# A fifth of eight key blocks goes to the DMA transposes, and the exponentials move a head ahead

## The chip, the cores and the metric

The kernel runs on one core of a Trainium2 chip. The metric is the device time of one execution in microseconds (us): 2887.59 us is the median of three runs before the change (2884.25 to 2888.34). The engines named below are TensorE (PE; its weight loads are shown apart as PEld), VectorE (DVE), ScalarE (ACT), GpSimd (POOL), and SyncE (SP), which here only issues DMAs.

## The reference

Two graph layers over 4096 nodes with 256 features. The first is an attention with 8 heads of 64 features, masked by a dense 4096 x 4096 adjacency matrix; the second is a normalised neighbour sum. Each ends in a residual sum and a layer norm. The change concerns the first alone.

```python
adj = jnp.maximum(adjacency_matrix, eye)
q = jnp.einsum('nd,hdk->hnk', node_matrix, Wqs)
k = jnp.einsum('nd,hdk->hnk', node_matrix, Wks)
v = jnp.einsum('nd,hdk->hnk', node_matrix, Wvs)
scores = jnp.einsum('hqk,hmk->hqm', q, k) * kd ** (-0.5)
scores = scores + IDENTITY_BIAS * eye - MASK_VAL * (1.0 - adj)
att = jax.nn.softmax(scores, axis=-1)
return jnp.einsum('hqm,hmk,hko->qo', att, v, Wo)
```

## The kernel before

The 4096 query rows are 32 tiles of 128. A tile goes through the 8 heads, so the attention is 256 steps "one head of one tile", called head steps here, numbered h = 0 to 7 in a tile. In one head step there is a row of 4096 scores for each of the 128 queries, held as float32 in `prob` (two buffers, for even and odd heads) and treated in four chunks of 1024 keys (c = 0 to 3) or eight blocks of 512 (s = 0 to 7).

For one head the work is:

- PE computes the scores (`scores`, L567): 16 matmuls of 512 columns, since queries are split into a high and a low float16 part.
- DVE adds the mask, takes the maximum and writes `prob` (`add_mask`, L982), once per chunk.
- ACT takes the exponential in place with the row sum (`exps`, L791), once per chunk.
- The probabilities have to be transposed before they can be multiplied with the values. Chunks 0 and 1 (blocks 0 to 3) are turned by PE (`turn`, L587, 16 transposes of 128 x 128 in float32); from each block ACT takes the high float16 part out of PSUM (`high`, L803) and DVE the rest (`low`, L994).
- Chunks 2 and 3 (blocks 4 to 7) are turned by DMA, which needs 16-bit data: the high plane of chunk 3 is made by POOL (`plane_high`, L476), that of chunk 2 by ACT (L798), both low planes by POOL (`plane_low`, L482). SP issues four DMA transposes for a head (`cross_high` L321, `cross_low` L325), two for each chunk, into `crossT`.
- PE multiplies with the values: 32 matmuls of 128 columns from `probT` (`values`, L598) and 32 from `crossT` (`cross_values`, L607), all into one PSUM tile `av_ps`. ACT and DVE scale the result (`take_low` L809, `keep_head` L1009).

Every engine's program is written out by hand as a function `slot(t, h)` for each head step. In it the stages of three heads stand side by side: g is the head of this step, g1 the next and g2 the one after. Each engine runs its own list in order, and they meet only in counting semaphores. SP's list holds also the loads: the adjacency in pieces of 512 KB (`next_piece`, L267), the diagonal block (L270), the tile of x (`next_x`, L334), and the queries of the next tile (`next_q`, two high and two low loads at once, L288) in steps 4 and 6. POOL turns the pieces into the mask (`write_mask`, L462) in steps 5 and 6. Steps 0 and 1 of a tile hold also the output projection of the tile before (`turn_att`, `project`).

Of the kernel before, what the change touches and what calls it, by code (L numbers as in the profile page):

```python
# [5 lines left out]
P = 128  # L6
# [15 lines left out]
def gnn_two_layers(nc, x, adj, Wks, Wqs, Wvs, Wo, W_neigh, b_neigh, W_self, b_self, out):  # L22
# [37 lines left out]
    with ExitStack() as ctx:  # L60
# [13 lines left out]
        probT = sb("probT", [P, NPT, BS, 2, P], F16)  # L74
# [6 lines left out]
        diag_bias = sb("diag_bias", [P, P], F32)  # L81
# [19 lines left out]

        vflat = vstack[:, :, :, :].rearrange("p h t k -> p (h t k)")
# [16 lines left out]
        attT = wflat[:, H // 2 * D + H * KD:H // 2 * D + 2 * H * KD]  # L119

# [48 lines left out]
        def bank_of(s):  # L169
            return turn_ps[s % 3]  # L170
# [36 lines left out]
        crossed = [sem(f"crossed_{i}") for i in range(2)]  # L207
        pool_step, mask_ready = sem("pool_step"), sem("mask_ready")
# [42 lines left out]
        def _(sp):  # L251
# [57 lines left out]
            def next_piece(t, c):  # L309

                if c == 3:
                    wait_apart(sp, mask_ready, t * NC + 1)
                else:
                    wait_apart(sp, mask_ready, (t - 1) * NC + (4 if c == 0 else c + 1))
                load_piece(t, c)
# [24 lines left out]
            def slot(t, h):  # L340
                g1, h1, _ = head(t, h, 1)
                g2, _, _ = head(t, h, 2)
# [25 lines left out]
                if live(g2):  # L368
                    cross_high(g2, 1)

            next_piece(1, 0)
            for h in (H - 2, H - 1):
                slot(-1, h)
# [11 lines left out]
            for i in range(2):  # L385
                sp.wait_ge(crossed[i], 32 * (T * H - 1))
            for i, (w, b) in enumerate(((W_self, b_self), (W_neigh, b_neigh))):
# [45 lines left out]
        def _(pool):  # L433
# [7 lines left out]
            def mask_diagonal(t):  # L441
# [5 lines left out]
                pool.tensor_scalar(diag_bias[:, :], diag_mask[:, :], IDENTITY_BIAS, None, ALU.max  # L447
                                   ).then_inc(diag_step, 1)
                wait_apart(pool, diag_step, 6 * t + 2)
                pool.tensor_tensor(diag_bias[:, :], diag_bias[:, :], ident[:, :], ALU.mult).then_inc(diag_step, 1)  # L450
# [3 lines left out]
                pool.tensor_tensor(diag_mask[:, :], diag_mask[:, :], diag_bias[:, :], ALU.add  # L454
# [30 lines left out]
            mask_diagonal(0)  # L485
# [727 lines left out]
```

## Time and profile before

| | |
|---|---|
| median of three runs | 2887.59 us |
| the profiled execution | 2883.65 us |
| its span | 2881.9 us |
| PE busy | 2846.1 us, 99% |
| ACT busy | 2285.3 us, 79% |
| DVE busy | 2260.5 us, 78% |
| POOL busy | 1561.1 us, 54% |
| SP's DMA queue, share of 16 engines | 73.3% |

Busy is the time in which an engine executes, and its share is of the whole span, over stages with different limits: first the keys and values (to about 190 us), then the attention (to about 2525 us), then the second layer. SP has no busy time in this table, since issuing a DMA is not counted as work; how long each issue occupies it stands in the order of time. A DMA's landing time runs from its issue to its semaphore.

### The profile page before, as it was taken

How to read it: one execution, taken by the hardware profiler on the slowest of the kernel's cores; microseconds unless marked ns; L12 is line 12 of the kernel's file. 1: busy time of each engine (PE TensorE's matmuls, PEld its weight loads, DVE VectorE, ACT ScalarE, POOL GpSimd, SP SyncE). 2: the span in 40 equal slices, each digit the busy share in tenths (PEclk: the TensorE clock that was granted, in tenths of full speed). 3: DMA queues.
4: the chain of work that ended last, by engine and by line, in shares of the span. 5: the costliest groups of instructions: out<-in, count | busy, mean ns of one | idle time of the engine just before them, and what ended most of it. 6: DMA issues, size and time to landing. Idle time of an engine off the chain costs nothing.

```text
span 2881.9 us, 82413 instructions
## 1 busy us (share of the span) xinstructions
PE 2846.1 (99%) x27656; PEld 2092.6 (73%) x27656; DVE 2260.5 (78%) x4807; ACT 2285.3 (79%) x3970; POOL 1561.1 (54%) x1094
## 2 busy tenths in 40 slices
PE   8999999999999999999999999999999999999999
PEld 4447777777777777777777777777777777745555
DVE  2358888888888888888888888888888888845555
ACT  3258888888888888888888888888888888846564
POOL 0016666666666666666666666666666666500000
PEclk9999999999999999999999999999999999999999
DMA  6628877777777777777777777777777777755674
GB/s 199 153 51 152 153 157 156 158 154 157 156 156 157 157 156 155 157 156 157 155 157 155 156 156 157 156 156 155 155 156 156 157 156 158 125 188 201 263 258 153
DMA packets 1210881, 462.95 MB, mean 161 GB/s; under 512 B 1162448, under 2 KB 1188304, under 8 KB 1204688
## 3 DMA queue, kind: packets, MB, share of 16 engines
q1 hardware_dynamic: 1210832, 462.33, 73.3%
q8 instruction: 27, 0.44, 0.1%
q14 instruction: 22, 0.18, 0.0%
HBM read 168.56 MB, written 16.78 MB: 64 GB/s over the span
## 4 chain that ended last, share of the span: by engine, by line
PE 93%; SPq 2%; DMA 2%; ACT 1%; POOL 1%; issue 1%; DVE 0%; POOLq 0%; DVEq 0%; ACTq 0%
PE banks L567 29%; PE banks L598 15%; PE banks L607 15%; PE banks L587 14%; PE banks L734 8%; PE banks L542 4%; PE banks L723 2%; PE banks L702 2%; PE banks L624 2%; PE banks L551 1%; SPq L325 1%; DMA flank<-in_adj_dram 1%; SPq L321 1%; POOL prob L482 1%; PE banks L616 0%
## 5 line engine op out<-in xcount | busy, mean ns | idle before, releaser
L982 DVE CUSTOM_DVE_ANT_0 prob<-banks,addmask 128x1024 f32<-128x1024 f32 x1024 | 1245.1, 1218 | 277.7 <-PE banks L567 171.4
L791 ACT ACTIVATE prob<-prob,neg_max 128x1024 f32<-128x1024 f32 x1024 | 1168.5, 1153 | 12.0 <-DVE neg_max L989 12.0
L482 POOL TENSOR_TENSOR prob<-prob,flank 128x1024 f16<-128x1024 f32 x512 | 1095.9, 2140 | 127.1 <-ACT flank L798 89.8
L994 DVE TENSOR_TENSOR probT<-banks,probT 128x512 f16<-128x512 f32 x1024 | 675.5, 681 | 31.5 <-ACT probT L803 31.4
L476 POOL CAST flank<-prob 128x1024 f16<-128x1024 f32 x256 | 265.4, 1037 | 750.6 <-ACT prob L791 747.2
L567 PE MATMUL banks<-kstack,q_hi 128*128 128x512 f16 x2048 | 609.3, 379 | 4.7 <-DVE chunk_max L982 2.7
L567 PE MATMUL banks<-kstack,q_lo 128*128 128x512 f16 x2048 | 609.2, 379 | 0.0
L598 PEld LDWEIGHTS banks<-vstack,probT 128*128 128x128 f16 x8192 | 509.7, 98 | 126.0 <-issue 10.8
L598 PE MATMUL banks<-vstack,probT 128*128 128x128 f16 x8192 | 582.7, 219 | 2.3 <-DVE probT L994 1.9
L803 ACT ACTIVATE probT<-banks 128x512 f16<-128x512 f32 x1024 | 555.2, 597 | 33.4 <-PE banks L587 1.0
L607 PE MATMUL banks<-vstack,crossT 128*128 128x128 f16 x8192 | 541.0, 219 | 4.5 <-DMA crossT<-prob 4.4
L607 PEld LDWEIGHTS banks<-vstack,crossT 128*128 128x128 f16 x8192 | 500.0, 98 | 58.6 <-DMA crossT<-prob 6.1
L587 PE MATMUL banks<-ident,prob 128*128 128x128 f32 x4096 | 533.9, 273 | 1.5 <-ACT prob L791 1.5
L587 PEld LDWEIGHTS banks<-ident,prob 128*128 128x128 f32 x4096 | 438.6, 140 | 1.9 <-ACT prob L791 1.7
L567 PEld LDWEIGHTS banks<-kstack,q_lo 128*128 128x128 f16 x2048 | 200.4, 98 | 241.6
L798 ACT ACTIVATE flank<-prob 128x1024 f16<-128x1024 f32 x256 | 271.6, 1061 | 2.0 <-DMA crossT<-prob 1.9
L809 ACT ACTIVATE row_low<-banks,inv_sum 128x64 f32<-128x64 f32 x256 | 80.4, 314 | 243.0 <-PE banks L598 243.0
L734 PE MATMUL banks<-vstack 128*128 128x512 f16 x1024 | 241.2, 379 | 0.0
L567 PEld LDWEIGHTS banks<-kstack,q_hi 128*128 128x128 f16 x2048 | 177.5, 98 | 74.3 <-DVE chunk_max L982 12.4
L791 ACT ACTIVATION_READ_ACCUMULATOR prob<-prob,neg_max 128x1 f32 x1024 | 208.9, 204 | 0.0
L734 PEld LDWEIGHTS banks<-vstack 128*128 128x128 f16 x1024 | 95.0, 98 | 91.6
L462 POOL TENSOR_SCALAR addmask<-flank 128x1024 f32<-128x1024 f32 x128 | 133.0, 1046 | 33.7 <-DMA flank<-in_adj_dram 23.5
(83 smaller groups left out, 1618.1 us busy)
## 6 DMA issues: line engine op xcount, KB each, us to landing
flank<-in_adj_dram SPq DMA_DIRECT2D x128, 512.0 KB, 4.3
addmask<-in_adj_dram SPq DMA_DIRECT2D x16, 2048.0 KB, 7.7
flank<-in_adj_dram SPq DMA_DIRECT2D x16, 2048.0 KB, 9.3
q_planes<-vstack SPq DMA_DIRECT2D x8, 1024.0 KB, 5.8
q_hi<-q_planes SPq DMA_DIRECT2D x128, 64.0 KB, 2.4
q_lo<-q_planes SPq DMA_DIRECT2D x128, 64.0 KB, 2.3
kstack<-vstack SPq DMA_DIRECT2D x16, 512.0 KB, 8.1
crossT<-flank SPq DMA_TRANSPOSE x512, 3.3
```

The source lines that it names most:

```text
L476: pool.tensor_copy(high_plane[:, 1, :], prob[:, h % 2, 3 * CHUNK:N]).then_inc(plane_high_ready[1], 1)
L482: pool.tensor_tensor(low_plane(h, i), prob[:, h % 2, first:first + CHUNK], high_plane[:, i, :], ALU.subtract).then_inc(plane_low_ready[i], 1)
L567: mm = pe.matmul(score_ps[c % 2][:, b, :], q[:, h, :], kstack[:, h, c * CHUNK + b * SUB:c * CHUNK + (b + 1) * SUB], start=(part == 0), sto ...
L587: mm = pe.transpose(bank_of(s)[:, b * P:(b + 1) * P], prob[:, h % 2, m * P:(m + 1) * P], ident[:, :])
L598: mm = pe.matmul(av_ps, probT[:, s % NPT, b, part, :], vstack[:, h, s * BS + b, :], start=(s == 0 and b == 0 and part == 0), stop=(s == 2 ...
L607: mm = pe.matmul(av_ps, crossT[:, i, part, b, :], vstack[:, h, CROSS[i] * CB + b, :], start=False, stop=False)
L734: mm = pe.matmul(banks[:, 4 + i, :], adjT[i][:, m * P:(m + 1) * P], gsplit[:, m].rearrange("p s d -> p (s d)"), start=(m == 0), stop=(m == ...
L791: act.activation(cols, cols, ACT.Exp, bias=neg_max[:, h % 2:h % 2 + 1], accum_out=chunk_sum[:, h % 2, c:c + 1]).then_inc(exp_ready, 1)
L798: act.activation(high_plane[:, 0, :], prob[:, h % 2, 2 * CHUNK:3 * CHUNK], ACT.Copy).then_inc(plane_high_ready[0], 1)
L803: act.activation(probT[:, s % NPT, :, 0, :], bank_of(s).rearrange("p (b q) -> p b q", b=BS), ACT.Copy).then_inc(hi_ready, 1)
L982: dve.tensor_tensor_reduce(prob[:, h % 2, cols], score_ps[c % 2].rearrange("p b n -> p (b n)"), addmask[:, cols], 1.0, LOWEST, ALU.add, AL ...
L994: dve.tensor_tensor(probT[:, s % NPT, :, 1, :], bank_of(s).rearrange("p (b q) -> p b q", b=BS), probT[:, s % NPT, :, 0, :], ALU.subtract). ...
```

## The change

PE transposes three blocks of a head instead of four (`TURNED = (0, 2, 3)`), and block 1 (`HALF`), half of chunk 0, is turned by a fifth DMA transpose. For it ACT writes a high plane of 512 columns and POOL a low one, both into the second half of chunk 3 of `prob`, which is free once POOL has read chunk 3; one DMA transpose moves both planes (1024 float16 columns, as each of the other four) into `halfT`, and PE takes its 8 value matmuls from there (`half_values`). The number of value matmuls stays 64 a head.

The orders of all engines change with it. ACT takes all four exponentials of head g1 in step g, where before it took two of g1 and two of g. `probT` has a buffer for each turned block. POOL writes the mask of chunk 1 in step 6 instead of 5. SP issues all five transposes of a head in one step and a piece's load between them in step 5.

```diff
-    NPE = NS // 2
+    TURNED = (0, 2, 3)
+    NPE = len(TURNED)
     CROSS = (2, 3)
+    HALF = 1
-    NPT = 3
-    NAV = NPE + len(CROSS)
-    EXP_COUNT = {3: 1, 0: 2, 2: 3, 1: 4}
+    NAV = NPE + len(CROSS) + 1
+    EXP_COUNT = {3: 1, 2: 2, 0: 3, 1: 4}
+    MASK_COUNT = {0: 1, 2: 2, 1: 3, 3: 4}
...
+        def half_planes(h):
+            return prob[:, h % 2, N - SUB:N].bitcast(F16).rearrange("p (s n) -> p s n", s=2)
...
+            def cross_half(g, h):
+                wait_apart(sp, half_low_ready, g + 1)
+                if later(g, 1):
+                    wait_apart(sp, av_done, g * NAV)
+                sp.dma_start_transpose(halfT[:, :, :, :].rearrange("p s b q -> p (s b) q"),
+                                       half_planes(h).rearrange("p s n -> p (s n)")).then_inc(half_crossed, 16)
...
                 if live(g1):
+                    cross_high(g1, 1)
                     cross_low(g1, h1, 1)
+                if h == 5 and more:
+                    next_piece(t + 1, 3)
+                if live(g1):
                     cross_high(g1, 0)
                     cross_low(g1, h1, 0)
-                if h == 5 and more:
-                    next_piece(t + 1, 3)
+                    cross_half(g1, h1)
...
-                if live(g2):
-                    cross_high(g2, 1)
...
+            def half_low(g, h):
+                wait_apart(pool, half_high_ready, g + 1)
+                planes = half_planes(h)
+                pool.tensor_tensor(planes[:, 1, :], prob[:, h % 2, HALF * SUB:(HALF + 1) * SUB], planes[:, 0, :],
+                                   ALU.subtract).then_inc(half_low_ready, 1)
...
+            def half_values(g, h):
+                pe.wait_ge(half_crossed, 16 * (g + 1))
+                for b in range(BS):
+                    for part in range(2):
+                        mm = pe.matmul(av_ps, halfT[:, part, b, :], vstack[:, h, HALF * BS + b, :],
+                                       start=False, stop=(b == BS - 1 and part == 1))
+                mm.then_inc(av_done, 1)
...
+            def plane_half(g, h):
+                act.wait_ge(exp_ready, g * NC + EXP_COUNT[0])
+                act.wait_ge(plane_low_ready[1], g + 1)
+                act.activation(half_planes(h)[:, 0, :], prob[:, h % 2, HALF * SUB:(HALF + 1) * SUB], ACT.Copy
+                               ).then_inc(half_high_ready, 1)
```

Where instructions moved, for the two engines the prediction speaks of most. On SP, in the loop over tiles, the end of step h = 4 and step h = 5, first before the change (L321 and L325 are the high and low transposes, L288 the queries, L267 a piece):

```order
L325 DMA_TRANSPOSE crossT<-prob 128x8x128 [waits plane_low_ready_0]
...
L334 DMA y_tile<-in_x_dram 128x256
...
L288 DMA q_hi<-q_planes 64x4x128 x2
...
L288 DMA q_lo<-q_planes 64x4x128 x2
...
L321 DMA_TRANSPOSE crossT<-flank 128x8x128 [waits av_done]
L325 DMA_TRANSPOSE crossT<-prob 128x8x128 [waits plane_low_ready_1]
...
L321 DMA_TRANSPOSE crossT<-flank 128x8x128 [waits av_done]
L325 DMA_TRANSPOSE crossT<-prob 128x8x128 [waits plane_low_ready_0]
...
L267 DMA flank<-in_adj_dram 128x1024
```

And the same place after it, with the names' lines shifted by 12 to 19 (L343 is the new transpose):

```order
L337 DMA_TRANSPOSE crossT<-prob 128x8x128 [waits plane_low_ready_0]
...
L343 DMA_TRANSPOSE halfT<-prob 128x8x128 [waits av_done]
...
L353 DMA y_tile<-in_x_dram 128x256
...
L300 DMA q_hi<-q_planes 64x4x128 x2
...
L300 DMA q_lo<-q_planes 64x4x128 x2
...
L333 DMA_TRANSPOSE crossT<-flank 128x8x128 [waits av_done]
L337 DMA_TRANSPOSE crossT<-prob 128x8x128 [waits plane_low_ready_1]
...
L279 DMA flank<-in_adj_dram 128x1024
...
L333 DMA_TRANSPOSE crossT<-flank 128x8x128 [waits av_done]
L337 DMA_TRANSPOSE crossT<-prob 128x8x128 [waits plane_low_ready_0]
```

The new transpose stands ahead of the loads of step 4, and the piece, which came behind both chunks' transposes, now stands ahead of chunk 2's.

On PE, one head step before (L587 turns, L567 scores, L598 and L607 values):

```order
L587 MATMUL banks<-ident,prob 128x128 x12
L567 MATMUL banks<-kstack,q_hi 128x512 x2
L567 MATMUL banks<-kstack,q_lo 128x512 x2
L567 MATMUL banks<-kstack,q_hi 128x512 x2
L567 MATMUL banks<-kstack,q_lo 128x512 x2
L598 MATMUL banks<-vstack,probT 128x128 x8
L587 MATMUL banks<-ident,prob 128x128 x4
L607 MATMUL banks<-vstack,crossT 128x128 x16
...
L607 MATMUL banks<-vstack,crossT 128x128 x16
```

and after (L615 turns, L597 scores, L626, L643 and the new L635 values):

```order
L615 MATMUL banks<-ident,prob 128x128 x8
...
L615 MATMUL banks<-ident,prob 128x128 x4
L626 MATMUL banks<-vstack,probT 128x128 x8
L643 MATMUL banks<-vstack,crossT 128x128 x16
L597 MATMUL banks<-kstack,q_hi 128x512 x2
L597 MATMUL banks<-kstack,q_lo 128x512 x2
L626 MATMUL banks<-vstack,probT 128x128 x8
L643 MATMUL banks<-vstack,crossT 128x128 x16
L597 MATMUL banks<-kstack,q_hi 128x512 x2
L597 MATMUL banks<-kstack,q_lo 128x512 x2
L626 MATMUL banks<-vstack,probT 128x128 x8
L635 MATMUL banks<-vstack,halfT 128x128 x8
```

The turns shrink from 16 to 12, and chunk 2's values (the second L643) stand ahead of the last scores and of 16 other value matmuls.

On ACT the order is now `take_low`, `high`, the exponential of chunk 3, `high`, that of chunk 2, `high`, the copy of chunk 2 (which waits until the transposes of chunk 2 of the head before have landed), the exponentials of chunks 0 and 1, and the new half plane.

## Rows read from the trace of the kernel before

**Rows 1.** The page: busy time and share of the span of each engine.
```profile
PE 2846.1 (99%) x27656; PEld 2092.6 (73%) x27656; DVE 2260.5 (78%) x4807; ACT 2285.3 (79%) x3970; POOL 1561.1 (54%) x1094
```

**Rows 2.** The page: the chain that ended last, by engine.
```profile
PE 93%; SPq 2%; DMA 2%; ACT 1%; POOL 1%; issue 1%; DVE 0%; POOLq 0%; DVEq 0%; ACTq 0%
```

**Rows 3.** Waits of PE: line, what it waited for, us in all, times, longest.
```profile
PE banks L607 <- DMA crossT<-prob: 4.4, 4, 2.4
```

**Rows 4.** Busy us of each engine in a stretch, PE's clock, DMA share, GB/s.
```profile
400.00:800.00 400.00, 399.97 (x4299) 313.97 (x4297) 346.28 (x729) 350.02 (x627) 270.80 (x189) 1.00 0.79 158
```

**Rows 5.** The chain in order of time: start us, us, what.
```profile
1191.96 1.31 PE banks L587 x12
1193.28 1.73 PE banks L567 x8
1195.89 0.89 PE banks L607 x16
...
1200.75 1.31 PE banks L587 x12
```

**Rows 6.** The page's costliest groups: busy us, mean ns of one, idle before.
```profile
L791 ACT ACTIVATE prob<-prob,neg_max 128x1024 f32<-128x1024 f32 x1024 | 1168.5, 1153 | 12.0 <-DVE neg_max L989 12.0
L482 POOL TENSOR_TENSOR prob<-prob,flank 128x1024 f16<-128x1024 f32 x512 | 1095.9, 2140 | 127.1 <-ACT flank L798 89.8
L994 DVE TENSOR_TENSOR probT<-banks,probT 128x512 f16<-128x512 f32 x1024 | 675.5, 681 | 31.5 <-ACT probT L803 31.4
...
L803 ACT ACTIVATE probT<-banks 128x512 f16<-128x512 f32 x1024 | 555.2, 597 | 33.4 <-PE banks L587 1.0
...
L798 ACT ACTIVATE flank<-prob 128x1024 f16<-128x1024 f32 x256 | 271.6, 1061 | 2.0 <-DMA crossT<-prob 1.9
```

**Rows 7.** Order of time: chunk 3's values, then SP's next high transpose.
```profile
1186.84 0.99 PEld L607 LDWEIGHTS banks<-vstack,crossT 128*128 128x128 f16 x16
...
1188.08 1.24 SPq L321 DMA_TRANSPOSE crossT<-flank  x1
```

**Rows 8.** Order of time, SP alone: start us, us it takes SP.
```profile
1192.76 1.29 SPq L325 DMA_TRANSPOSE crossT<-prob  x1
1194.37 0.34 SPq L334 DMA_DIRECT2D y_tile<-in_x_dram  x1
1195.01 1.40 SPq L288 DMA_DIRECT2D q_hi<-q_planes  x2
1196.60 1.29 SPq L288 DMA_DIRECT2D q_lo<-q_planes  x2
1198.20 1.27 SPq L321 DMA_TRANSPOSE crossT<-flank  x1
1199.57 1.28 SPq L325 DMA_TRANSPOSE crossT<-prob  x1
1201.06 1.23 SPq L321 DMA_TRANSPOSE crossT<-flank  x1
1202.38 1.29 SPq L325 DMA_TRANSPOSE crossT<-prob  x1
...
1220.74 1.28 SPq L325 DMA_TRANSPOSE crossT<-prob  x1
1222.34 0.35 SPq L267 DMA_DIRECT2D flank<-in_adj_dram  x1
1223.24 1.26 SPq L321 DMA_TRANSPOSE crossT<-flank  x1
```

**Rows 9.** Landing of all transposes, then of the one issued at 1223.24.
```profile
DMA to landing us min/median/max: 3.0/3.2/5.4
...
DMA to landing us min/median/max: 4.5/4.5/4.5
```

**Rows 10.** As rows 4: transposes back to back, then one alone.
```profile
1199.50:1200.50 1.00, 1.00 (x17) 0.88 (x16) 0.73 (x3) 0.45 (x2) 1.00 (x2) 1.00 1.11 210
...
1213.00:1215.00 2.00, 2.00 (x31) 1.83 (x30) 2.00 (x6) 2.00 (x5) 1.84 (x2) 1.00 0.71 137
```

More of the change, by code:

```diff
@@ L493, in slot @@
                 if h == 4 and more:
-                    mask_diagonal(t + 1)
+                    mask_diagonal(t + 1, diag_bias)
                 if live(g1):
                     plane_high(g1, h1)
-                    plane_low(g1, h1, 1)
                 if h == 5 and more:
                     write_mask(t + 1, 0, diagonal)
+                if h == 6 and more:
+                    write_mask(t + 1, 1, diagonal)
+                if live(g1):
+                    plane_low(g1, h1, 1)
                 if h == 6 and more:
@@ L570, in scores, with turn @@
                 mm.then_inc(scores_ready, 1)
-            def turn(g, h, t, s):
-                if s % 2 == 0:
-                    pe.wait_ge(exp_ready, g * NC + EXP_COUNT[s // 2])
-                if s == 3:
-                    pe.wait_ge(lo_ready, g * NPE + 1)
-                elif s == 0 and later(g, 1):
-                    pe.wait_ge(lo_ready, g * NPE)
-                elif s == 1 and h == 1 and later(t, 1):
+            def turn(g, h, t, k):
+                s = TURNED[k]
+                pe.wait_ge(exp_ready, g * NC + EXP_COUNT[s // 2])
+                if k == 1 and h == 1 and later(t, 1):
@@ L582, in turn @@
                     pe.wait_ge(attT_ready, t)
-                elif s == 2 and h == 2 and later(t, 1):
+                elif k == 2 and h == 2 and later(t, 1):
                     pe.wait_ge(y_added, t)
+                elif later(g, 1):
+                    pe.wait_ge(lo_ready, (g - 1) * NPE + k + 1)
                 for b in range(BS):
                     m = s * BS + b
-                    mm = pe.transpose(bank_of(s)[:, b * P:(b + 1) * P], prob[:, h % 2, m * P:(m + 1) * P],
+                    mm = pe.transpose(bank_of(k)[:, b * P:(b + 1) * P], prob[:, h % 2, m * P:(m + 1) * P],
@@ L658, in slot @@
                 if live(g):
-                    values(g, h, 3)
+                    values(g, h, 2)
+                    half_values(g, h)
             for h in (H - 2, H - 1):
@@ L819, in slot @@
                 g1, h1, _ = head(t, h, 1)
-                if live(g):
-                    exps(g, h, 2)
-                if live(gb):
-                    high(gb, 3)
-                if h == 1 and later(t, 1):
-                    take_turned(t - 1)
-                if live(g):
-                    plane_high(g, h)
-                    exps(g, h, 1)
                 if live(gb):
@@ L832, in slot @@
                     high(g, 0)
+                if live(g1):
+                    exps(g1, h1, 3)
+                if live(g):
                     high(g, 1)
+                if live(g1):
+                    exps(g1, h1, 2)
+                if live(g):
                     high(g, 2)
                 if live(g1):
-                    exps(g1, h1, 3)
+                    plane_high(g1, h1)
                     exps(g1, h1, 0)
+                    exps(g1, h1, 1)
+                if h == 0 and later(t, 1):
+                    take_turned(t - 1)
+                if live(g1):
+                    plane_half(g1, h1)
             slot(-1, H - 1)
@@ L1040, in slot @@
                 if live(g):
[L1041 removed]
+                    low(g, 2)
                 if h == 2 and later(t, 1):
```

102 lines of the change are left out of this document (51 added, 51 removed).

## The prediction

> **What bounds the kernel now.** I read the busy times first. PE is busy for 99% of the span, the next engine for 79% [rows 1], and the chain that ended last lies on PE for 93% [rows 2]. PE's waits say how tight this is: the largest one inside the attention is 4.4 us in four waits, for a DMA transpose [rows 3]. So in the attention nobody makes PE wait, and it runs at a granted clock of 1.00 [rows 4]. The chain in order of time gives the length of a head step: from 1191.96 to 1200.75, 8.79 us. It also gives the parts: 12 turns 1.31, so 0.44 for 4; 8 score matmuls 1.73; 16 value matmuls 0.89 [rows 5]. The other engines are not far behind. In 400 us, which is 400 / 9.06 = 44 steps (32 tiles of 8 in the 2320 us or so of the attention, 72.5 a tile with the projection), ACT is busy 350.0, or 7.9 us a step, DVE 7.8, POOL 6.1, and the DMA engines 0.79 of the time [rows 4]. The last view to read is SP's own order of time, since SP has no busy share on the page: one transpose holds it for about 1.3 us, and the next follows 1.32 to 1.49 after the start of the last [rows 8]. That is 5.6 us of each step now, beside the loads.
>
> **PE.** Four turns of 0.44 go from every head step, and the value matmuls stay 64. A step becomes 8.79 - 0.44 = 8.35 us, and over 256 steps PE does 112.6 us less. If nobody made PE wait, this would be the gain.
>
> **ACT, DVE and POOL.** ACT loses a `high` (0.60) and gets a copy of 512 columns from SBUF, which no row shows; it lies between half the copy of 1024 columns, 0.53, and the whole, 1.06 [rows 6]. I take 0.53, nearest to the `high` of equal size. ACT then stays at 7.9 of 8.35, with the copy at 1.06 at 8.4. DVE loses 0.68 and has 7.1. POOL gets half a low plane, 1.07 (at most a whole one, 2.14), and has 7.2 to 8.3. With the values taken all three fit beside PE: I cost them at nothing, and their cover is PE's 8.35. The exponentials a head ahead remove a wait that PE hardly had [rows 3]; what they cost is the start: before its first turn PE waits for two more exponentials, 2 x 1.15 = 2.3 us, once. The mask of chunk 1 in step 6 delays DVE's second chunk by less than 1 us, and the scores that need its buffer stand 2.5 us later.
>
> **SP, where the cover is thin.** Five transposes a step take SP 1.37 + 1.49 + 1.32 + 1.49 + 1.49 = 7.2 us of 8.35 (the fifth counted as another high one, since it also has two waits) [rows 8]. 1.2 is left. The queries add 1.59 + 1.60 = 3.2 in steps 4 and 6, the tile of x 0.64 + 0.12, each of four pieces 1.60 + 0.90 - 1.49 = 1.0, the diagonal and the store about as much. Over a tile this is 57.3 + 6.4 + 0.8 + 6 = 70.5 us of SP, against 8 x 8.35 + 2.2 = 69.0 us of PE (2.2: the projection, 72.5 - 8 x 8.79). So SP cannot keep up with a PE that never waits, and the loads come in a burst.
>
> Follow the burst, in us from the first turn of step 4. PE's order puts chunk 3's values at 3.50 (turns 0.88, scores 1.73, turns 0.44, values 0.45) and chunk 2's at 5.70 (0.89 + 0.86 + 0.45 later). SP may issue its first transpose 1.24 after chunk 3's values began [rows 7], at 4.74. Then 6.11, 7.60, 8.92, the fifth at 10.41, x at 12.02, queries at 12.66, and the first transpose of step 5 only at 15.85. Its low one is at 17.22, the piece at 18.82, chunk 2's high one at 19.72 and its low one at 21.04. It lands 3.2 later [rows 9], at 24.24. Step 6 began at 16.70, so this is 7.54 in step 6, where PE wants it at 5.70: **a wait of 1.84**. The piece adds to it. A transpose issued 0.90 behind a piece landed after 4.5 instead of 3.2 [rows 8, 9], and chunk 2's high one stands exactly so. The low one follows it by 1.32, and may be late by 0 to 1.1: the wait is 1.8 to 2.9.
>
> Two smaller waits follow. With the landing at up to 8.6 of step 6, ACT's copy of the next chunk 2 begins there, and two exponentials stand behind it: 8.6 + 0.95 + 2.3 = 11.9, against a turn of step 7 at 11.25 + 0.44, so 0.2 to 0.4. And the fifth transpose of step 6 is held by that late exponential, the half plane and POOL's low one (11.9 + 0.53 + 1.07 and the signals between): issued at 13.8, then queries 1.6 + 3.2, then 1.37 + 1.49 + 1.32 and 3.2 to land, 26.0. Steps 6 and 7 took 11.25 + 8.75, so this is 6.0 in step 0 of the next tile against 5.70: 0.3. In steps 0 and 1 PE has 2.2 more to do, and the backlog is gone. Per tile the sum is 2.4 (all low) to 3.6 (all high). I take the middle, 3.0, since rows bear out both ends. It occurs for the 31 tiles which load a next tile's queries: 93 us.
>
> **The sum.** 2883.65 - 112.6 + 2.3 + 93 = 2866.4 us for the profiled execution. The median of the runs is 3.9 above the profiled one, so **2870 us**. With 2.4 a tile it is 2851, with 3.6 it is 2889.
>
> **DMA engines.** A transpose alone keeps the 16 engines 0.71 x 2.0 = 1.42 us busy by their packets, and back to back the share reads 1.11, so one needs 1.3 us [rows 10]. Now 0.79 x 9.06 = 7.2 a step; with a fifth 8.6, against 1.11 x 8.6 (a step with waits and projection) = 9.5. They are 90% full, and landing times can only grow.
>
> A rule speaks here. The stretch back to back shows 210 GB/s [rows 10]. The Trainium skill, Advanced Engine Details and Errata, section "X-Bar Transpose (TRN2)", has these transposes as fast as regular DMAs, 350 to 400 GB/s. This trace does not agree; by that rule the 256 KB would move in about 0.7 us, an estimate from that page, the piece would delay the transposes less, and the sum would lean to 2851.
>
> **Rivals.** First, the queue hides it: PE never waits for SP in step 6. The gain is then whole but for 0 to 0.5 a tile: 2887.6 - 112.6 + 2.3 = 2777, up to 2793. For it speaks that before the change the same bursts of queries cost PE nothing [rows 3]; against it, that SP then had 8.79 - 5.6 = 3.2 to spare in each step where it now has 1.2, and that the 1.84 rests on issue times alone. 0.2.
>
> Second, slower: the DMA queue's landing times grow. The mechanism is that of the burst, in steps 6 and 0, where each us of landing is a us of PE's wait. It decides at 112.6 / 31 = 3.6 a tile, which is the upper end of my own sum. With 0.5 us more in each of the two steps the waits are 3.6 + 1.0 = 4.6: 2777 + 31 x 4.6 = 2920. For it speak the maximum landing of 5.4 [rows 9] and engines 90% full; against it, that the median landing is 3.2 at a share of 0.79. 0.2.
>
> Third, ACT becomes the bound: if the half plane costs 1.06, ACT needs 8.4 a step and its waits for the end of the values come on top, some 0.1 to 0.3 x 256 = 25 to 75 us above the whole gain, partly in the same time as the waits for SP: 2802 to 2875. The row of the same width from PSUM, 0.60, speaks against it. 0.1.
>
> My forecast, waits of 2.4 to 3.6 a tile, has 0.5 and its own range is 2850 to 2890.
>
> **Chances.** A measurement of this kernel can tell 0.2%, or 5.8 us, from no change: 2881.8 to 2893.4. Of the forecast's 0.5, waits above 3.35 fall in it, 0.13, and 0.02 above it. Faster: 0.35 + 0.2 + 0.09 = 0.64. Same: 0.13. Slower: 0.23. The range reaches down into the first rival's upper reach, and up to the second's price: 2790 to 2920.
>
> **What would show it.** Right: PE waits for `crossT` before chunk 2's values in step 6 of each tile, 2 to 3 us each, and hardly elsewhere; turns 12 a step; SP issuing without a gap from step 4 to step 7; steps 2 to 4 at 8.35. The DMA share rises from 0.79 to about 0.95. The first rival: steps of 8.35 throughout, SP with gaps. The second: landing times with a median above 3.7 and PE's waits in step 0 as well. The third: ACT busy above 8.2 a step, and PE waiting for exponentials in every step. I am wrong altogether if a step without loads is not 8.35, since the whole gain rests on it.

## The result: slower by 5.6%, and the profile after

The changed kernel takes 3045.8 us (median of 4, 3036.3 to 3064.8) against 2886.1 of the kernel before (median of 4): a ratio of 1.056, interval 1.054 to 1.058. The prediction was 2870 us, so it is wrong by 176 us and in sign. The profiled execution took 3048.5 us.

The page of the changed kernel (busy time and share of the span; the instruction queue; the chain by engine):

```profile
PE 2822.4 (93%) x26632; PEld 2023.9 (66%) x26632; DVE 2107.9 (69%) x4551; ACT 2297.8 (75%) x3970; POOL 1849.0 (61%) x1350
...
q1 hardware_dynamic: 1481168, 529.47, 86.1%
q8 instruction: 125, 2.05, 0.3%
...
PE 57%; SPq 17%; DMA 9%; issue 9%; POOL 5%; ACT 3%; POOLq 0%; DVE 0%; ACTq 0%; DVEq 0%
```

Against [rows 1, 2]: PE executes 1024 matmuls less, as counted on, but is busy for 93% of a longer span, not 99%, and its part of the chain falls from 93% to 57%. SP's queue, the DMAs and "issue" have taken 35%. The line that I had no eye for is q8: 125 transfers of instructions, 16 KB each. The page of the kernel before has this line with 27:

```profile
q8 instruction: 27, 0.44, 0.1%
```

PE's waits in the changed kernel (us in total, times, longest):

```profile
PE banks L643 <- DMA crossT<-prob: 113.7, 68, 5.1
PE banks L615 <- issue: 35.4, 11, 3.7
PE banks L597 <- DMA q_lo<-q_planes: 22.1, 29, 1.2
PE banks L597 <- issue: 14.3, 10, 1.8
```

The first row is the wait that was predicted, at the line of the values from DMA blocks; it was 4.4 us before [rows 3]. "issue" is PE waiting for nothing that a semaphore or DMA explains. The third row is PE waiting for the next tile's queries.

Three tiles of the changed kernel by stretch (columns as in [rows 4]):

```profile
1197.00:1282.00 85.00, 73.45 (x757) 55.75 (x758) 58.09 (x124) 64.12 (x115) 57.80 (x42) 0.98 0.98 167
1459.70:1534.70 75.00, 71.13 (x752) 54.68 (x749) 57.76 (x125) 63.96 (x114) 57.92 (x43) 0.98 0.91 179
754.50:829.10 74.60, 70.28 (x751) 53.57 (x749) 58.09 (x125) 63.20 (x114) 57.84 (x43) 1.00 0.92 180
```

All do the same work, but one takes 10 us more. The stretch 1215.5 to 1300.1 has 9 instruction transfers on q8, the stretch 1459.7 to 1534.7 has none. Counted tile by tile (from one tile's projection to the next), 12 tiles of 31 have none and a median of 74.8 us. The first and the last two have some as PE enters and leaves its loop, as in the kernel before. The other 16 have 4 to 9, and a mean of 80.4. In the kernel before, no tile in the middle of the loop has any, and the median of these 28 is 72.45.

PE's loop runs 30 times, so it returns to its first instruction 29 times. 11 of these returns bring 9 transfers each (99 of the 125), and these are the 11 waits for "issue" at L615 above. Such a return is called a refetch below. One refetch touches two tiles of the count by projections, since the projection stands in step 1.

The end of one disturbed tile and the start of the next, PE in order of time (start us, us, then in brackets the idle time before it and its cause):

```profile
1264.29 1.78 PE L643 MATMUL banks<-vstack,crossT 128*128 128x128 f16 x16 [3.85 <-DMA crossT<-prob]
1265.86 1.06 PE L597 MATMUL banks<-kstack,q_hi 128*128 128x512 f16 x2
1266.72 1.06 PE L597 MATMUL banks<-kstack,q_lo 128*128 128x512 f16 x2
...
1269.49 0.59 PE L597 MATMUL banks<-kstack,q_hi 128*128 128x512 f16 x2
...
1280.73 1.26 PE L615 MATMUL banks<-ident,prob 128*128 128x128 f32 x8 [3.62 <-issue]
...
1284.28 0.61 PE L597 MATMUL banks<-kstack,q_lo 128*128 128x512 f16 x1 [1.00 <-issue]
```

Three costs stand under each other. First the predicted wait before chunk 2's values of step 6, 3.85 us here. Then, right behind that wait, the same matmuls take 1.06 for two instead of 0.59: the granted clock is at its lower level, 1.2 GHz. Then, at the first instruction of the loop's next pass, 3.62 us of "issue", and 1.00 a little later. The clock by stretch:

```profile
1264.00:1268.00 4.00, 3.71 (x26) 2.59 (x27) 1.23 (x2) 3.73 (x6) 2.13 (x1) 0.57 1.02 199
1268.00:1272.00 4.00, 4.00 (x41) 3.08 (x39) 3.54 (x9) 3.18 (x7) 1.93 (x2) 1.00 0.83 160
```

The mean of 0.57 in the first 4 us is almost wholly the lower level; the second stretch is whole. One such stretch lasts 3.4 us, in which PE does 1.7 us less work.

Quiet steps are as predicted. PE's first turns of three of them:

```profile
1219.02 1.04 PE L615 MATMUL banks<-ident,prob 128*128 128x128 f32 x8
...
1227.37 1.04 PE L615 MATMUL banks<-ident,prob 128*128 128x128 f32 x8
...
1235.71 1.04 PE L615 MATMUL banks<-ident,prob 128*128 128x128 f32 x8
```

8.35 and 8.34 us apart. SP around the wait of step 6:

```profile
1253.53 1.26 SPq L333 DMA_TRANSPOSE crossT<-flank  x1
1254.90 1.27 SPq L337 DMA_TRANSPOSE crossT<-prob  x1
1256.49 0.36 SPq L279 DMA_DIRECT2D flank<-in_adj_dram  x1
1257.07 1.25 SPq L333 DMA_TRANSPOSE crossT<-flank  x1
1258.44 2.26 SPq L337 DMA_TRANSPOSE crossT<-prob  x1
1261.05 1.97 SPq L343 DMA_TRANSPOSE halfT<-prob  x1
```

The order is the one worked out in the prediction, but behind the piece the issues take 2.26 and 1.97 us instead of the 1.29 and 1.3 of [rows 8]. Over the whole execution (ns, min/median/max) such an issue takes:

```profile
L337 SPq DMA_TRANSPOSE crossT<-prob x512: 1231/1280/2978, 201.8 to 2678.7; - x171
```

The chain has the low transpose of 1258.44 landing after 5.8:

```profile
1258.44 5.80 DMA crossT<-prob
1264.29 1.78 PE banks L643 x16
```

Of the page's costliest groups, ACT's copy of chunk 2 and the two new operations (columns as in [rows 6]):

```profile
L830 ACT ACTIVATE flank<-prob 128x1024 f16<-128x1024 f32 x256 | 270.9, 1058 | 254.0 <-DMA crossT<-prob 253.4
...
L509 POOL TENSOR_TENSOR prob<-prob 128x512 f16<-128x512 f32 x256 | 297.2, 1161 | 125.9 <-ACT prob L837 125.2
...
L837 ACT ACTIVATE prob<-prob 128x512 f16<-128x512 f32 x256 | 159.0, 621 | 0.0
```

ACT's half plane takes 0.62, POOL's half 1.16. ACT waits 253 us for transposes to land, and PE's waits for ACT are still small (2.8 us in all at L615).

### The profile page after: what moved, and what is told of

It is laid out like the page before. It is cut to its first block, busy times and chain, and to the rows that moved or that the text cites. A ratio compares the mean times of both kernels' runs of the same rounds, so it can differ in the third digit from the quotient of the medians.

```text
span 3046.8 us, 84547 instructions
## 1 busy us (share of the span) xinstructions
PE 2822.4 (93%) x26632; PEld 2023.9 (66%) x26632; DVE 2107.9 (69%) x4551; ACT 2297.8 (75%) x3970; POOL 1849.0 (61%) x1350
## 3 DMA queue, kind: packets, MB, share of 16 engines
q8 instruction: 125, 2.05, 0.3%
## 4 chain that ended last, share of the span: by engine, by line
PE 57%; SPq 17%; DMA 9%; issue 9%; POOL 5%; ACT 3%; POOLq 0%; DVE 0%; ACTq 0%; DVEq 0%
PE banks L597 16%; PE banks L643 8%; DMA crossT<-prob 8%; PE banks L766 7%; PE banks L626 6%; PE banks L615 6%; SPq L333 5%; SPq L337 5%; PE banks L572 4%; POOL prob L503 3%; SPq L300 2%; PE banks L635 2%; PE banks L755 2%; PE banks L660 2%; SPq L343 2%
## 5 line engine op out<-in xcount | busy, mean ns | idle before, releaser
L503 POOL TENSOR_TENSOR prob<-prob,flank 128x1024 f16<-128x1024 f32 x512 | 1088.8, 2139 | 110.5 <-ACT flank L830 80.4
L643 PE MATMUL banks<-vstack,crossT 128*128 128x128 f16 x8192 | 552.6, 221 | 115.1 <-DMA crossT<-prob 113.7
L597 PE MATMUL banks<-kstack,q_hi 128*128 128x512 f16 x2048 | 624.9, 387 | 25.0 <-DMA q_lo<-q_planes 22.1
L597 PE MATMUL banks<-kstack,q_lo 128*128 128x512 f16 x2048 | 628.0, 388 | 14.3 <-issue 14.3
L643 PEld LDWEIGHTS banks<-vstack,crossT 128*128 128x128 f16 x8192 | 484.7, 99 | 129.9 <-DMA crossT<-prob 129.3
L1042 DVE TENSOR_TENSOR probT<-banks,probT 128x512 f16<-128x512 f32 x768 | 524.1, 683 | 56.2 <-ACT probT L842 47.6
L842 ACT ACTIVATE probT<-banks 128x512 f16<-128x512 f32 x768 | 453.3, 591 | 87.9 <-PE banks L615 66.6
L626 PEld LDWEIGHTS banks<-vstack,probT 128*128 128x128 f16 x6144 | 417.0, 99 | 132.8 <-issue 12.9
L626 PE MATMUL banks<-vstack,probT 128*128 128x128 f16 x6144 | 478.4, 222 | 1.8 <-DVE probT L1042 1.8
L615 PE MATMUL banks<-ident,prob 128*128 128x128 f32 x3072 | 434.3, 276 | 41.6 <-issue 35.4
L615 PEld LDWEIGHTS banks<-ident,prob 128*128 128x128 f32 x3072 | 351.6, 142 | 103.4 <-issue 42.7
L597 PEld LDWEIGHTS banks<-kstack,q_lo 128*128 128x128 f16 x2048 | 203.9, 100 | 272.1 <-issue 38.9
L509 POOL TENSOR_TENSOR prob<-prob 128x512 f16<-128x512 f32 x256 | 297.2, 1161 | 125.9 <-ACT prob L837 125.2
L597 PEld LDWEIGHTS banks<-kstack,q_hi 128*128 128x128 f16 x2048 | 181.4, 99 | 103.4 <-issue 22.7
L635 PE MATMUL banks<-vstack,halfT 128*128 128x128 f16 x2048 | 160.9, 223 | 0.0
L837 ACT ACTIVATE prob<-prob 128x512 f16<-128x512 f32 x256 | 159.0, 621 | 0.0
```

The source lines that it names most:

```text
L503: pool.tensor_tensor(low_plane(h, i), prob[:, h % 2, first:first + CHUNK], high_plane[:, i, :], ALU.subtract).then_inc(plane_low_ready[i], 1)
L509: pool.tensor_tensor(planes[:, 1, :], prob[:, h % 2, HALF * SUB:(HALF + 1) * SUB], planes[:, 0, :], ALU.subtract).then_inc(half_low_ready, 1)
L597: mm = pe.matmul(score_ps[c % 2][:, b, :], q[:, h, :], kstack[:, h, c * CHUNK + b * SUB:c * CHUNK + (b + 1) * SUB], start=(part == 0), sto ...
L615: mm = pe.transpose(bank_of(k)[:, b * P:(b + 1) * P], prob[:, h % 2, m * P:(m + 1) * P], ident[:, :])
L626: mm = pe.matmul(av_ps, probT[:, k, b, part, :], vstack[:, h, TURNED[k] * BS + b, :], start=(k == 0 and b == 0 and part == 0), stop=False)
L643: mm = pe.matmul(av_ps, crossT[:, i, part, b, :], vstack[:, h, CROSS[i] * CB + b, :], start=False, stop=False)
```

## The experiments

**The orders alone.** Block 1 is turned by PE again, so the transposes are four per head; the new orders and the exponentials a head ahead stay.

```
-    TURNED = (0, 2, 3)
+    TURNED = (0, 1, 2, 3)
...
                     values(g, h, 2)
-                    half_values(g, h)
+                    values(g, h, 3)
```

> The new orders and the exponentials a head ahead, but block 1 is again turned by TensorE and there is no fifth DMA transpose. Theory (the loads and the fifth transpose overfill SyncE's list, and PE waits behind it): SyncE has 5.6 us a head step as before the change, so 2880 to 2900 us, PE's waits under 0.5 us a tile, granted clock 1.00, no instruction fetches inside the loop. Rival (the new orders themselves cost the time): 2950 us or more, with the same waits before chunk 2's values as in the changed kernel.

Measured 2911.2 us (2909.7 to 2912.8), ratio 1.009, interval 1.007 to 1.010: 11 above the theory's range and far below the rival's 2950. q8 has 27 transfers, a tile is 73.4 us. One of its tiles, and its largest wait:

```profile
1000.00:1073.40 73.40, 72.51 (x779) 56.80 (x777) 64.02 (x133) 62.81 (x114) 48.63 (x35) 1.00 0.78 155
```

```profile
PE banks L622 <- DMA crossT<-prob: 22.6, 32, 2.0
```

The orders are a small part of the loss, 24 us, of which 18 are PE's wait for transposes that now stand later (22.6 in all, 4.4 before [rows 3]). Between this kernel and the changed one lie the other 135, but they are not all the fifth transpose's own: the runs below show that 87 of them are refetches.

**Queries spread.** The eight loads of the next tile's queries go out in pairs in steps 2, 3, 6 and 0.

```
...
-                if h == 4 and more:
-                    next_q(t, 0)
-                if h == 6 and more:
-                    next_q(t, 1)
+                if h == 2 and more:
+                    next_q(t, 0, (0,))
+                if h == 3 and more:
+                    next_q(t, 0, (1,))
+                if h == 6 and more:
+                    next_q(t, 1, (0,))
+                if h == 0 and later(t, 1):
+                    next_q(t - 1, 1, (1,))
```

> The changed kernel with the four query loads of steps 4 and 6 spread in pairs over steps 2, 3, 6 and 0; the same DMAs, the same bytes. Theory (the burst of loads on SyncE): the wait of 3 us before chunk 2's values in step 6 falls below 2 us, the clock does not halve, a tile takes 71 to 73 us instead of 74.8, in all 2850 to 2930 us depending on how many tiles still fetch instructions. Rival (the 16 DMA engines are full, whoever issues when): 3000 us or more.

Measured 3050.5 us, from 3007 to 3084 (the profiled execution is the 3007). The total missed the theory's range and lies in the rival's, but for another reason than the rival's: q8 has 116 transfers, that is, 10 returns of the loop refetch. The 13 tiles without any take 73.1 against 74.8, have no stretch at the lower clock, and wait 1.6 us at most: about the effect that was expected (71 to 73).

**Queries merged.** The query planes are stored twice over, so that one transfer of 128 partitions replaces two of 64.

```
...
-                    for half in range(2):
-                        sp.dma_start(q[half * KD:(half + 1) * KD, part * HH:(part + 1) * HH, :], ...
+                    sp.dma_start(q[:, part * HH:(part + 1) * HH, :], ...
```

> The changed kernel with the query planes stored twice in DRAM, so that one DMA of 128 partitions does what two of 64 did: SyncE issues 4 query loads a tile instead of 8, the bytes of a tile are the same (the first stage writes 8 MB more). Theory (SyncE's issue time): 3.2 us less of issuing a tile, so PE's waits fall from about 4 us a tile to 1 to 2 and the time to 2880 to 2950 us. Rival (DMA engines full): the bytes are the same, 3000 us or more.

Measured 3029.5 us, from 2963 to 3059, again missed, with 161 instruction transfers in the profiled execution (3026.6). Only 5 tiles are free of them, and these have a median of 71.35, less than a tile before the change. SP's time for a query load is 0.38 with 128 partitions, against 1.40 and 1.29 for two of 64 [rows 8]. These two kernels put the question: what brings the instruction transfers, which are worth more than everything else?

**Array kept busy.** 24 dummy transposes of the identity, in step 6 ahead of the values that wait.

```
                     values(g, h, 1)
+                    if h in (6,):
+                        for _ in range(24):
+                            pe.transpose(bank_of(0)[:, 0:P], ident[:, :], ident[:, :])
                     cross_values(g, h, 0)
```

> The changed kernel with 24 more TensorE transposes of the identity, whose result nobody reads, before chunk 2's values of step 6, where PE waits about 3 us. They take 2.6 us. Theory (the halved clock of 3.4 us a tile is a consequence of PE's idle time there and costs 1.7 us): the clock stays at 1.00 in tiles without fetches, a tile takes 73 us instead of 74.8, in all about 50 us less than the changed kernel: 2990 us. If the clock has nothing to do with the idle time: the same 3046 us, or more by what the transposes add.

Measured 2960.4 us (2958.9 to 2962.4), ratio 1.026: 30 below the expectation. The clock keeps at 0.999, as meant, but a tile is still 74.8 and not 73:

```profile
1046.00:1121.00 75.00, 73.00 (x781) 56.53 (x779) 58.54 (x125) 63.69 (x114) 58.27 (x43) 1.00 0.92 181
```

PE's busy time has grown and its waits have shrunk by as much (for transposes from 113.7, refetches and all, to 23.1 us). So it is not PE's work that sets the length of this tile. SP's list does: summed over the 28 tiles without refetches, its issues and the gaps under 0.5 us between them take 72.2 of 74.8 us. In the kernel before it was 54.3 of 72.6.

The gain is elsewhere: q8 is at 27, no transfer in the loop. Either the shorter idle time did that, or the 48 more instruction words in PE's loop (a matmul is taken as two), or the place of the loop: the same 24 transposes stand also in the program for tile 0, which is written out ahead of the loop, so the loop begins 48 words later.

**The words without the work.** In their place 48 waits that are always met, again in the loop and in tile 0 ahead of it.

```
+                    if h == 6:
+                        for _ in range(48):
+                            wait_apart(pe, x_loaded[0], 16)
                     cross_values(g, h, 0)
```

> 48 waits that are always met (on a transfer that landed at the kernel's start) stand in step 6 of every tile, between chunk 1's and chunk 2's values, where the dummy transposes stood that ended the instruction transfers inside the loop: the same place, the same number of instruction words, but no work on the array. Theory A (the length or the place of TensorE's loop in its instruction memory decides the refetches): no instruction transfers inside the loop, 27 in all instead of 125, every tile near the 74.8 us of the changed kernel's undisturbed tiles, so 3046 - 19 x 3.8 - 15 = 2955 to 2985; the halved clock stays in most tiles. Theory B (the long idle and the halved clock ahead of the loop's end decide; the dummy transposes helped because they kept the array busy): refetches in half of the tiles as before, 3020 to 3060. [...]

Measured 2973.9 us (2972.8 to 2978.5), ratio 1.031. Theory A holds: q8 at 27, tiles of 75.1. Theory B falls, since the array idled for 3.4 to 3.5 us and the clock was halved in most tiles (25 of 28; mean 0.981). The waits are not free: in the trace each starts 106 ns after the one before, 5.1 us for 48 (1095.3 to 1100.4 in one tile), of which the array idles 3.4 to 3.5, where it would have waited 2.3 to 2.9 for the transposes. The trace books 45.8 us of this as "issue".

**The place of the loop.** The 48 met waits stand ahead of PE's loop, whose body is untouched. This is the moved kernel of the text below.

```
             pe.wait_ge(wo_loaded, 32)
+            for _ in range(48):
+                wait_apart(pe, x_loaded[0], 16)
             with pe.Fori(1, T - 1) as t:
```

> The same 48 met waits, but ahead of TensorE's loop: the loop keeps its length of 1597 words (a matmul taken as two) and starts 48 words later, so its last word lies at 148 of a block of 256 words instead of 100. Theory A1 (the place of the loop against the 256-word blocks decides): few or no refetches, 2955 to 2985. Theory A2 (its length decides: 1597 words refetch, 1624 and 1645 do not) and theory B (the idle decides): refetches stay, 3020 to 3060.

Measured 2958.7 us (2957.7 to 2960.8), ratio 1.025, interval 1.024 to 1.027:

```profile
q8 instruction: 27, 0.44, 0.1%
```

Only the place of the loop in the program has moved, by 48 instructions, and 87 us are gone: 8 for each of the 11 refetches. Its other waits are those of the changed kernel, and two of its tiles:

```profile
PE banks L643 <- DMA crossT<-prob: 94.1, 67, 2.9
PE banks L597 <- DMA q_lo<-q_planes: 29.7, 30, 1.5
...
1122.90:1197.80 74.90, 70.44 (x752) 53.59 (x750) 58.24 (x125) 63.60 (x115) 57.83 (x43) 1.00 0.92 179
1946.80:2021.40 74.60, 71.15 (x752) 54.77 (x750) 57.85 (x125) 63.53 (x114) 57.72 (x43) 0.98 0.91 179
```

Of the 28 tiles inside the loop 14 have a stretch at the lower clock and 14 have none. Their medians are 74.83 and 74.86: PE is busy for 1.0 us longer and idles 1.0 less. Here the halved clock costs nothing, since SP sets the pace (its issues and short gaps take 72.0 of 74.8).

**The same done to the kernel before.** 222 met waits ahead of its loop bring this to the place where the changed kernel's loop begins.

> The kernel before the change with 222 met waits ahead of TensorE's loop, so that the loop (1624 words, unchanged) starts at the same place in a 256-word block as the changed kernel's (39 against 40) and ends at 127. Theory A1 (place decides): instruction transfers appear inside the loop of a kernel that never had one, 2887 + 10 to 19 tiles x 5 = 2940 to 2980. Theory A2 and B (length, or the long idle): none appear, 2887 to 2895 (the 222 waits run once, ahead of the loop, a few us at most).

Measured 3171.9 us (3167.1 to 3177.0), ratio 1.099, interval 1.097 to 1.101: far above even theory A1's figure, since all 29 returns refetch (29 x 9 transfers beside the 28 of the run that follows), not a part of them. Its loop begins at word 40 of a block, exactly as the changed kernel's; the 39 of the expectation is one too low, and so is the 87 of the next one.

```profile
q8 instruction: 289, 4.73, 0.6%
```

```profile
PE banks L598 <- issue: 99.8, 30, 23.1
PE banks L587 <- issue: 68.1, 29, 2.6
```

```profile
1050.80:1132.70 81.90, 75.89 (x782) 57.97 (x781) 62.96 (x135) 63.79 (x114) 48.72 (x35) 0.96 0.75 139
```

A tile is 81.9 instead of 72.45, with 9 instruction transfers in each: 5 us of "issue", and a clock of 0.96 that costs 3.4 (75.89 busy against 72.5). The kernel before had this hazard too, and happened to lie well: that is luck, and no merit of its orders.

**And moved on by 48.** 270 met waits.

> The kernel before the change with 270 met waits ahead of TensorE's loop instead of 222, which cost 3171.9: its loop of 1624 words now starts at 87 of a 256-word block (222 waits: 39) and ends at 175 (127). Theory A1 (the place alone decides): no instruction transfers inside the loop, and the time of before: 2885 to 2895. Rival (the waits ahead of the loop themselves, or the longer program, bring the refetches): 3160 to 3190 again.

Measured 2917.6 us (2915.0 to 2918.7), ratio 1.011. One instruction transfer more than before in all, none inside the loop, and a tile is as before:

```profile
1046.80:1119.30 72.50, 72.50 (x781) 56.93 (x781) 62.75 (x133) 63.31 (x114) 48.82 (x35) 1.00 0.79 155
```

The place decides, not the waits nor the program's length. The time is 31 above that of before and not 0 to 10: the first projection stands at 319.1 instead of 288.5, so the 270 waits cost 30.6 us, once, and the same goes for 26.6 us of the run with 222.

**All together, waits inside the loop.** Queries merged and spread, and the 48 waits in step 6.

> The query planes stored twice over so that a tile's queries come in 4 transfers of 128 partitions instead of 8 of 64, one at a time over steps 2, 3, 6 and 0, and the 48 met waits in TensorE's loop. Undisturbed tiles of the merged kernel took 71.35 us. Theory A (the loop's words decide the refetches): none left, 32 x 70.8 to 71.4 instead of 32 x 72.45: 2830 to 2865, faster than both kernels. Theory B: refetches in most tiles as with the merged queries alone, 2960 to 3040.

Measured 2939.3 us (2935.8 to 2943.9), ratio 1.019: missed. No refetches, but the 48 waits hold PE for 3.5 us in every tile. A tile without a stretch at the lower clock is 72.6, 12 with one are 74.3, 7 with a double one (6.8 us) are 75.2:

```profile
PE banks L651 <- issue: 109.6, 31, 4.4
```

**Merged, waits ahead of the loop.**

> The changed kernel with its loop moved 48 words (which alone gave 2958.7, with undisturbed tiles of 74.9) and the query planes stored twice over, so that a tile's queries come in 4 transfers of 128 partitions instead of 8 of 64. The five undisturbed tiles of the merged kernel took 71.35. Theory (with the refetches gone the rest is SP's and the queue's time, which the merging takes back): 2958.7 - 30 x (74.9 - 71.4) + 3 = 2855 to 2875, faster than the kernel before. Rival (those five tiles were no fair sample: the waits come back as chunk 2's values wait for the piece's transposes): 2890 to 2920.

Measured 2876.1 us (2865.7 to 2879.6), ratio 0.995, interval 0.994 to 0.997, 1 above the theory's range and below the rival's; a tile is 71.3. The wait for queries is gone, and that for transposes is 2 us a tile. Here a stretch at the lower clock does lengthen a tile: 6 tiles with one take 73.1, 22 without 71.4. The bytes of the queries are the same as in the moved kernel and a tile is 3.5 us shorter, so what is saved is issues, or the number of transfers, and not bytes.

```profile
PE banks L645 <- DMA crossT<-prob: 67.2, 36, 4.5
```

**Merged and spread, waits ahead of the loop.**

> As the merged and moved kernel, and the 4 query transfers of a tile spread one at a time over steps 2, 3, 6 and 0, so that none stands in front of the transposes of step 4 to 6. The run with the waits inside the loop had 3.5 us of their own time in it and 1 to 2 halved stretches of 1.7 us, tiles of 72.6 without one: 69.0 + 0.3 to 1.5 of waits, no halved clock: 2958.7 - 30 x (74.9 - 70.0) = 2795 to 2855, the best of all. Rival (the wait for the piece's transposes stays as in the merged kernel): same as that one within 0.3%.

Measured 2839.6 us (2835.7 to 2842.0), ratio **0.984**, interval 0.982 to 0.985: faster than both kernels. Its page, its wait, and two tiles:

```profile
PE 2754.2 (97%) x26632; PEld 1993.5 (70%) x26632; DVE 2096.5 (74%) x4551; ACT 2285.3 (81%) x3970; POOL 1844.4 (65%) x1350
```

```profile
PE banks L651 <- DMA crossT<-prob: 37.1, 36, 4.7
```

```profile
1085.00:1155.20 70.20, 69.40 (x753) 53.73 (x750) 57.69 (x125) 63.32 (x114) 57.58 (x43) 1.00 0.97 190
1155.20:1225.60 70.40, 69.33 (x751) 53.66 (x749) 57.62 (x125) 63.41 (x114) 57.57 (x43) 1.00 0.97 192
```

The theory holds. PE's work is 69.3 to 69.4 a tile, the wait 0.8 to 1.0. The DMA engines are 97% busy, and SP's issues with their short gaps take 68.6 of 70.4 us, so PE, SP and the DMA engines are all near their ends; which of them would hold next was not tested.

**What the fifth transpose is worth then.** The orders alone, with merged and spread queries.

> The new orders with TensorE turning block 1 itself, so four transposes by DMA per head as before the change (2911.2 as it stood), now with the query planes stored twice over and the 4 query transfers spread over steps 2, 3, 6 and 0. Theory (of the 24 us that the orders alone cost, the waits of 0.6 us per tile for the last transposes are the queue's and go, the rest stays as work): 2911.2 - 31 x 0.6 = 2885 to 2900, so that the fifth transpose, at a free queue, is worth 45 to 60 us against 2839.6. Rival (the orders are free once the queue is, and cost only because the transposes ran late): 2865 to 2880.

Measured 2895.5 us (2891.2 to 2896.7), ratio 1.003, interval 1.002 to 1.004. The total lies in the theory's range, but the trace speaks for the rival in the loop: PE hardly waits there for transposes (0.5 us from 371 to 2500 us; 5.1 in the whole execution).

```profile
1026.10:1098.70 72.60, 72.60 (x784) 57.07 (x781) 63.90 (x133) 63.28 (x114) 48.68 (x35) 1.00 0.76 156
```

A tile is 72.6, or 0.15 above before by the medians, so the orders are nearly free once the queue is; the rest is ahead of the first projection, which stands 9.3 us later (297.8 against 288.5), with the doubled stores of the query planes in it. The fifth transpose is worth 2895.5 - 2839.6 = 56 us, and some 2 more, since only the 2839.6 has the 48 waits in it.

## Why the prediction was wrong

It was 2870 and the result 3045.8. Two steps failed, and either would have been enough: without a single refetch the kernel takes 2958.7, which is still slower than before and above the range's 2920. The profiled execution can be divided, with the moved kernel (no refetches in its loop) and the first projection as marks: 3048.5 against the 2866.4 of the sum, 182 us. (The medians differ by 176, since the profiled execution lay 2.7 above its median here and 3.9 below it before.)

| | us |
|---|---|
| refetches, and what they pull behind them (spans 3046.8 - 2959.0, and 2.4 that the 48 waits took) | 90 |
| the 31 tiles from the first to the last projection: 2300.1 in the moved kernel, 2223.1 by the sum (2238.3 before, less 246 x 0.44, plus 93) | 77 |
| the start: first projection at 295.6, by the sum at 286.4 (288.5 + 2.3 - 10 x 0.44) | 9 |
| behind the last projection: 360.9 against 355.1, not looked into | 6 |

*PE, -0.44 a step: right.* Steps are 8.35. With few waits a tile has 69.3 to 69.4 of work against the 69.0 of the prediction; in the quiet tiles of the changed and the moved kernel it is 70.2 at full clock, and why was not looked into.

*"If nobody made PE wait, this would be the gain": the step that failed first.* The sum had waits for semaphores and DMAs in it and nothing for the fetching of the instructions themselves, and that took 90 us. PE's loop, counted in the built program, has 1624 words before (a matmul as two) and 1597 after, so it became shorter; what changed is where it begins and ends. The kernel before begins at word 2122, the changed one at 2088; moved to 2136 it is quiet, and the kernel before, moved to 2344, is not.

The Trainium skill, Runtime: NRT & Kernel Launch, section "Instruction fetch mechanics", says that PE holds 2048 instructions, refilled in blocks of 256 ahead of execution, and that a taken branch to a block outside the current window of two stalls. The 16 KB per transfer agree with its blocks (2.05 MB / 125). The window of two does not agree: by it every return over some 1600 words would stall, and 28 tiles of the kernel before have no transfer at all. That a loop of this size can stay, and can also lose its own head at every return, the page does not say and the runs show.

Counted in blocks of 256, the quiet loops end at 148, 161 and 175 (196 and 223 where they have more words), the two disturbed ones at 100 and 127. The disturbed ones both begin at 40, the quiet ones at 74, 88 and 112 (the three runs with 48 more words inside the loop begin at 88, as the moved kernel does, so their place alone would explain them). Whether the start or the end counts was not told apart.

The transfers of one refetch start at 1275.24 us, before the loop's end is reached, then at 1277.98, 1281.69, 1286.01 and on through the pass; the first turn of that pass comes at 1280.73. So I take it that fetching ahead past the end drops the head; this is a reading, not shown. Nor is it shown why the changed kernel refetches at 11 returns of 29 and the kernel before, moved to 2344, at all 29: timing must have a part, for the three kernels with the changed loop at 2088 varied by 28 to 96 us from run to run, and all others by 14 at most.

*ACT, DVE and POOL at nothing: right.* The half plane came out at 0.62, not 0.53, POOL's half at 1.16, not 1.07; PE's list of waits names neither. The third rival is out. Of the start, the exponentials' 2.3 was about right (with the orders alone the first projection stands 1.6 later), but the changed kernel's stands 7.1 later: the other 5.5 come with the fifth transpose and had no term.

*SP, where the cover is thin: the second step that failed, though the wait it is about came true.* The wait before chunk 2's values in step 6 is there, 2.3 to 2.9 us in the 28 quiet tiles of the moved kernel (median 2.5), against 1.8 to 2.9 predicted. What was wrong is its surroundings. The prediction gave SP 70.5 us of a tile, let the backlog go in steps 0 and 1, and put a tile at 69.0 of PE and 3.0 of waits. Measured, SP's issues and short gaps take 72.0 of 74.8, and a tile is 2.9 longer than the sum's 72.0. The mis-sized term is SP's time for an issue. I took 1.3 throughout; behind a piece it takes 2.26 and 1.97, and over the execution 176 of 1280 transposes hold SP for more than 1.5 us, where before the change 24 of 1024 did. The landing I took at 3.2; here it was 5.8. The second rival's mechanism was there, in part: the maximum landing went from 5.4 [rows 9] to 7.0, while the median went from 3.2 to 3.3 only.

*A wait that the chain of issue times passed over.* The queries of step 4 stand behind five transposes, and the first scores of step 6, those of the next tile's first head, wait for them: 29.7 / 30 = 1.0 a tile. I had counted their time on SP, not who needs them. The merged loads take this wait away wholly.

*The clock, in no term.* A wait of over 2 us was followed in 9 of the 12 quiet tiles by 3.4 us at the lower level. The prediction took a wait at its own length. Here that was harmless, for in the moved kernel a tile with such a stretch and one without are equally long; in the merged one it is 1.7 us a time. I had expected the clock to be a cost here too, and the run with dummy transposes shows it was not.

*DMA engines 90% full:* 0.91 and 0.92 in quiet tiles, 0.97 where PE waits least. *Landing times above a median of 3.7 would show the second rival:* they did not, and the time was beyond its 2920 all the same. *"I am wrong altogether if a step without loads is not 8.35":* it was 8.35, and the forecast was wrong altogether; that test guarded the gain and nothing guarded the rest.

The orders had no price in the sum beyond the start: they cost 24 us with the queries as they were and 0.15 a tile with the queries merged and spread.

## What to carry to other kernels

When PE's loop is as long as these (some 1600 words, a matmul as two), any edit to the program can bring refetches; look at the instruction queue's count on the page before blaming the edit, and move the loop by some dozens of instructions as a control. An experiment that changes instruction counts, as nearly every one does, is read by its tiles without such transfers, else the total hides the effect (merged queries: 71.3 in these tiles, 3029.5 in all, and 2876.1 once the loop lay well). Before adding work to the engine that issues the DMAs, sum its own order of time over a whole period, with issue times as they are behind the large loads, and take load off it first: with the loop lying well, the fifth transpose lost 2958.7 - 2911.2 = 47 us with the queries as they were, and gained 56 with half as many loads, spread out. And before repairing a cost that a trace shows, ask whether that engine sets the pace: dummy transposes cured the halved clock and left the tile as long as it was.

## What the runs showed of the hardware

- 48 instructions ahead of a loop moved the time by 87 us, and 222 ahead of an unchanged loop by 287 (27 of it their own time). A refetching tile costs up to 10 us of 72 to 75: 3 to 5 us of "issue", later transposes, and lower clock.
- Waits on PE that are already met follow each other after 106 ns (5.1 us for 48). Ahead of the loop 48 of them delayed the first projection by 2.4 us, 222 by 26.6 and 270 by 30.6.
- One transpose issue holds SP for 1.23 to 1.29 us at a free queue and up to 2.98 for a low one in the changed kernel, the long ones mostly right behind a piece's load (in one tile of the moved kernel the low ones behind a piece took 1.68 to 2.46, all other transposes 1.23 to 1.28). A query load of 128 partitions holds it for 0.38, two of 64 for 1.3 to 1.4 and move the same bytes.
- After an idle time of 3.4 to 3.5 us PE ran at 1.2 GHz for 3.4 us or more in most tiles, but not in each: with the 48 waits inside the loop in 25 of 28, with merged and spread queries too in 19 of 28, after the same 3.5 us. After 2.3 to 2.9 us it was 14 of 28. What decides is open.
